# Mixing 64 x 64 matrices on the two row halves of TensorE, instead of one block-diagonal 128 x 128 product

### Which function is being tuned?

```python
def _L0_cond_ref(x, embedding, W0, b0, W1, b1, W2, b2, weight, bias_k):
    ...
    att = jax.nn.softmax((h @ W2 + b2) / T, axis=-1)          # one set of 8 weights per sample
    agg_w = jnp.einsum('bk,koi->boi', att, weight[..., 0])    # a 64 x 64 matrix per sample
    agg_b = att @ bias_k
    out = jnp.einsum('boi,bih->boh', agg_w, x) + agg_b[:, :, None]
    return out
...
x = x + _L0_ffn_ref(_L0_cond_ref(x, ...), ...)    # 1024x1024 product, gates, low-rank experts
x = x + _L1_ffn_ref(_L1_cond_ref(x, ...), ...)    # grouped convolution over 1024, then the same again
```

### What does the change do?

`mix_matrix` no longer holds a 128 x 128 block-diagonal matrix but two 64-column slots, one for even and one for odd tiles; rows 0 to 63 hold the first sample's matrix and rows 64 to 127 the second's. Each row tile of `x` is multiplied by two products of 64 rows and 64 columns, one on each half of the rows; the two write to different PSUM banks. VectorE and GpSimd write the sum straight into the slot, and ScalarE's `place_m`, the buffer `agg` and the zero fill go. The eviction reads both banks at once in pieces of 64 columns, in two operations a tile from the second tile on (before: from the fourth). The first tile is mixed in two halves of four row tiles instead of chunks of two; tile 2's chunks are no longer spread between other products.

```diff
@@ -122,8 +122,7 @@
         mixbuf = sb("mixbuf", [P, 2, MODES * C])
         mixT, prod = (mixbuf[:, i, :].rearrange("p (k o) -> p k o", k=MODES) for i in range(2))
-        agg = sb("agg", [P, C])
-        mix_matrix = sb("mix_matrix", [P, P])
+        mix_matrix = sb("mix_matrix", [P, 2, C])
@@ -151,14 +150,9 @@
         psT_flat = psT[:, :, :].rearrange("p h n -> p (h n)")
 
-        def mixed_chunk(n, c, chunks=1):
-
-            if n == 0:
-                return (psT[:, 0, 0:CH], psT[:, 1, 0:CH], psB[:, 4, 0:CH], psB[:, 5, 0:CH])[c]
-            if n < CHUNKED:
-                return psT[:, c % 2, 0:CH]
-            return psT_flat[:, c * CH:(c + chunks) * CH]
-
+        def mixed_banks(n, k):
+
+            return psB[:, 4:6, (k - KT // 2) * C:] if n == 0 and k >= KT // 2 else psT[:, :, k * C:]
@@ -238,7 +232,7 @@
         up_hi, up_lo, up_lo_pool = sem("up_hi"), sem("up_lo"), sem("up_lo_pool")
 
-        prod_ready, agg_ready, m_ready = sem("prod_ready"), sem("agg_ready"), sem("m_ready")
+        prod_ready, m_ready = sem("prod_ready"), sem("m_ready")
         modes_halved, modes_halved_pool = sem("modes_halved"), sem("modes_halved_pool")
@@ -407,7 +401,6 @@
                 last = pool.memset(iota[:, e:e + 1], float(e))
             last.then_inc(consts, 1)
-            pool.memset(mix_matrix[:, :], 0.0)
             pool.memset(stage[:, :, NW - 1:NW], 0.0).then_inc(consts, 1)
@@ -462,7 +455,7 @@
             pool.tensor_tensor(prod[:, 0:2, :], prod[:, 0:2, :], prod[:, 2:4, :], ALU.add).then_inc(modes_halved_pool, 1)
             pool.wait_ge(modes_halved_pool, 2)
-            pool.tensor_tensor(agg[:, :], prod[:, 0, :], prod[:, 1, :], ALU.add).then_inc(agg_ready, 1)
+            pool.tensor_tensor(mix_matrix[:, 1, :], prod[:, 0, :], prod[:, 1, :], ALU.add).then_inc(m_ready, 1)
             for k in LOW_W_POOL[0]:
@@ -521,13 +514,6 @@
             act.dma_start(mixT, mixw).then_inc(mix_in, 16)
 
-            def place_m(n):
-
-                act.wait_ge(agg_ready, n)
-                act.wait_ge(mixed, NC * n)
-                nc.scalar.copy(mix_matrix[0:C, 0:C], agg[0:C, :])
-                nc.scalar.copy(mix_matrix[C:P, C:P], agg[C:P, :]).then_inc(m_ready, 1)
-
             def split_y(n, layer, halves):
@@ -550,7 +536,7 @@
                 act.wait_ge(att_copied, 1)
-                act.wait_ge(agg_ready, n - 1)
+                act.wait_ge(m_ready, n)
                 for k in range(MODES):
@@ -588,7 +574,6 @@
             split_y_quarter(1)
             split_y(0, 0, range(1, 2))
-            place_m(1)
             split_w(3, 0)
@@ -603,7 +588,6 @@
                     split_y(2, 0, range(1, 2))
                     high_ht(0, 0)
-                    place_m(3)
                     return
@@ -618,8 +602,6 @@
                         act.wait_ge(b0_in, 16)
                         nc.scalar.copy(Bhi[:, 0, :], b0raw).then_inc(up_hi, 1)
-                    if lay2 == 0:
-                        place_m(n + 2)
                 elif last_of_0:
@@ -677,9 +659,9 @@
                 dve.wait_ge(prod_ready, n + 1)
-                dve.wait_ge(m_ready, n)
-                nc.vector.tensor_reduce(agg[:, :], prod.rearrange("p k o -> p o k"), AX.X, ALU.add)\
-                    .then_inc(agg_ready, 1)
+                dve.wait_ge(mixed, NC * (n - 1))
+                nc.vector.tensor_reduce(mix_matrix[:, n % 2, :], prod.rearrange("p k o -> p o k"), AX.X, ALU.add)\
+                    .then_inc(m_ready, 1)
@@ -688,22 +670,24 @@
                 j, par = divmod(n, 2)
-                at_once = 1 if n < CHUNKED else 2
+                at_once = 1 if n == 0 else 2
                 if 0 in chunks and n < 2:
                     dve.wait_ge(row_copied, n + 1)
                 elif 0 in chunks:
                     dve.wait_ge(row_loaded[par], 16 * j)
                 for c in chunks[::at_once]:
                     h = c // 2
-                    dve.wait_ge(mixed, NC * n + c + at_once)
+                    dve.wait_ge(mixed, NC * (n + 1) if n else 2 * h + 2)
                     if n:
                         dve.wait_ge(yhi_half, 2 * n + h - 1)
                         dve.wait_ge(ylo_half, 2 * n + h - 1)
                     part = slice(c * CH, (c + at_once) * CH)
                     tiles = at_once * CH // P
-                    nc.vector.tensor_tensor(Y[:, part].rearrange("p (b n) -> p b n", b=tiles),
-                                            mixed_chunk(n, c, at_once).rearrange("p (b n) -> p b n", b=tiles),
-                                            bcast(row[:, par, :], 1, tiles), ALU.add).then_inc(y_chunk, at_once)
+                    nc.vector.tensor_tensor(Y[:, part].rearrange("p (k a o) -> p k a o", k=tiles, a=2),
+                                            mixed_banks(n, c * CH // P)[:, :, 0:tiles * C]
+                                            .rearrange("p a (k o) -> p k a o", k=tiles),
+                                            bcast(row[:, par, :].rearrange("p (a o) -> p a o", a=2), 1, tiles),
+                                            ALU.add).then_inc(y_chunk, at_once)
@@ -797,9 +781,7 @@
             nc.vector.tensor_tensor(prod[:, 0:2, :], prod[:, 0:2, :], prod[:, 2:4, :], ALU.add).then_inc(modes_halved, 1)
             dve.wait_ge(modes_halved, 2)
-            dve.wait_ge(consts, 3)
-            nc.vector.tensor_tensor(mix_matrix[0:C, 0:C], prod[0:C, 0, :], prod[0:C, 1, :], ALU.add)
-            nc.vector.tensor_tensor(mix_matrix[C:P, C:P], prod[C:P, 0, :], prod[C:P, 1, :], ALU.add).then_inc(m_ready, 1)
+            nc.vector.tensor_tensor(mix_matrix[:, 0, :], prod[:, 0, :], prod[:, 1, :], ALU.add).then_inc(m_ready, 1)
             dve.wait_ge(mm_cond, 8)
@@ -965,20 +947,20 @@
             mm = nc.tensor.matmul
 
-            def mix(n, c):
-
-                if c == 0:
+            def mix(n, ks=range(KT)):
+
+                if 0 in ks:
                     wait_for_x(pe, n)
                     pe.wait_ge(m_ready, n + 1)
-                if 0 < n < CHUNKED:
-                    pe.wait_ge(y_chunk, NC * n + c - 1)
-                elif n >= CHUNKED and c == 0:
-                    pe.wait_ge(y_chunk, NC * n)
-                for t in range(2):
-                    k = 2 * c + t
-                    last = mm(mixed_chunk(n, c)[:, t * P:(t + 1) * P], x_tile(n)[:, k * P:(k + 1) * P], mix_matrix[:, :],
-                              start=True, stop=True)
-                last.then_inc(mixed, 1)
+                    if n:
+                        pe.wait_ge(y_chunk, NC * n if n > 1 else 2)
+                for k in ks:
+                    for a in range(2):
+                        own = slice(a * C, (a + 1) * C)
+                        last = mm(mixed_banks(n, k)[:, a, 0:C], x_tile(n)[own, k * P:(k + 1) * P],
+                                  mix_matrix[own, n % 2, :], start=True, stop=True)
+                    if k % 2:
+                        last.then_inc(mixed, 1)
@@ -1088,12 +1070,11 @@
             pe.wait_ge(dve_cond, 6)
             mm(arow_bank, att_turned, bias_diag[0:2 * MODES, :], start=True, stop=True).then_inc(mm_cond, 1)
-            mix(0, 0)
+            mix(0, range(KT // 2))
             pe.wait_ge(dve_cond, 7)
             for n in range(2):
                 mm(row_banks[n], one_tile(n, P), arow, start=True, stop=True).then_inc(mm_cond, 1)
-            for c in range(1, NC):
-                mix(0, c)
+            mix(0, range(KT // 2, KT))
@@ -1125,8 +1106,7 @@
                     base_part(0, 0, True)
                     base_part(0, 2, False)
-                    for c in range(NC):
-                        mix(1, c)
+                    mix(1)
                     for k in range(3, 5):
@@ -1144,14 +1124,11 @@
                     base_part(1, 4, False)
                     base_part(0, 4, True)
-                    mix(2, 0)
                     base_part(0, 5, True)
-                    mix(2, 1)
+                    mix(2)
                     base_part(0, 6, True)
-                    mix(2, 2)
                     base_part(0, 7, True, ends=True)
                     base_part(1, 5, False)
-                    mix(2, 3)
                     for k in range(6, KT):
@@ -1160,8 +1137,7 @@
                         if i == 5:
                             up(0, 0)
-                    for c in range(NC):
-                        mix(3, c)
+                    mix(3)
                     return
@@ -1187,8 +1163,7 @@
                         turn(n - 1)
                     if lay1 == 0 and n > 2 and k == MIX_AFTER:
-                        for c in range(NC):
-                            mix(n + 1, c)
+                        mix(n + 1)
                     if lay1 == 1 and k in conv_after:
```

### What does the profiler show before the change?

The page is one execution under the profiler, slowest core; times in us unless marked ns, Lnnn a source line. Parts: engine busy times, 40 slices in busy tenths (PEclk is TensorE's granted clock), DMA queues, the critical chain, the costliest instruction groups (busy, mean ns, idle before and its releaser), DMA issues.

```text
span 292.3 us, 5297 instructions; the slowest of 8 cores (291.3 to 292.3 us)
## 1 busy us (share of the span) xinstructions
PE 286.3 (98%) x1699; PEld 278.7 (95%) x1699; DVE 163.7 (56%) x522; ACT 60.9 (21%) x139; POOL 100.8 (35%) x144
## 2 busy tenths in 40 slices
PE   7999999999999999999999999999999999999995
PEld 7799998999999999999999999999999999999994
DVE  0489526775658393825376574564736537275261
ACT  2559602111302021104641001010010101001000
POOL 3198930382534374143609630030302103030210
PEclk9999999999999999999999999999999999999999
DMA  6998391646044223847662490945929267320412
GB/s 172 299 322 294 100 337 65 147 116 151 8 123 112 84 72 96 192 154 161 150 139 94 95 200 29 190 83 117 173 79 177 49 168 131 81 65 0 144 74 73
DMA packets 30187, 38.85 MB, mean 133 GB/s; under 512 B 10496, under 2 KB 21328, under 8 KB 30160
## 3 DMA queue, kind: packets, MB, share of 16 engines
q1 hardware_dynamic: 29872, 38.04, 51.0%
q10 hardware_dynamic: 288, 0.47, 0.7%
HBM read 30.11 MB, written 8.40 MB: 132 GB/s over the span
## 4 chain that ended last, share of the span: by engine, by line
PE 95%; DVE 2%; issue 2%; DVEq 0%; POOL 0%; ACT 0%; POOLq 0%; ACTq 0%
PE psB L1016 61%; PE psT L995 10%; PE psB L1042 8%; PE psB L1117 7%; PE psT L979 5%; PE psT L1049 2%; DVE Wlo L741 1%; DVE Y L704 0%; PE psB L1094 0%; DVE Ylo L726 0%; PE psB L1029 0%; PE psT L1058 0%; DVE mixbuf L796 0%; DVE outb L765 0%; ACT Yhi L547 0%
## 5 line engine op out<-in xcount | busy, mean ns | idle before, releaser
L1016 PE MATMUL psB<-Whi,Yhi 128*128 128x384 f32 (+1 forms) x336 | 82.4, 345 | 0.0
L1016 PE MATMUL psB<-Wlo,Yhi 128*128 128x384 f32 (+1 forms) x336 | 80.4, 339 | 0.0
L1016 PE MATMUL psB<-Whi,Ylo 128*128 128x384 f32 (+1 forms) x336 | 80.2, 339 | 0.0
L1016 PEld LDWEIGHTS psB<-Whi,Ylo 128*128 128x128 f32 x336 | 61.2, 188 | 0.0
L1016 PEld LDWEIGHTS psB<-Whi,Yhi 128*128 128x128 f32 x336 | 59.9, 189 | 1.4
L1016 PEld LDWEIGHTS psB<-Wlo,Yhi 128*128 128x128 f32 x336 | 61.1, 189 | 0.1
L444 POOL TENSOR_TENSOR res<-res,bias 128x256 f32<-128x256 f32 x32 | 23.0, 750 | 94.2 <-DMA res<-x_scratch 94.2
L891 DVE STREAM_TRANSPOSE HT<-weighted_low 32x32 f32<-32x32 f32 x176 | 35.6, 202 | 2.2
L765 DVE TENSOR_TENSOR outb<-psB,res 128x512 f32<-128x512 f32 (+1 forms) x33 | 20.8, 669 | 27.1 <-PE psB L1042 27.1
L422 POOL TENSOR_TENSOR Wlo<-stage,Whi 128x290 fp32r<-128x290 f32 (+1 forms) x28 | 28.2, 1041 | 15.8 <-DVE weighted_low L880 9.1
L995 PE MATMUL psT<-taps,conv_x 128*128 128x128 f32 x256 | 31.1, 275 | 0.0
(11 more groups left out here) (126 smaller groups left out, 285.8 us busy)
## 6 DMA issues: line engine op xcount, KB each, us to landing
stage<-in_l0w SPq DMA_DIRECT2D x8, 580.5 KB, 13.4
stage<-in_l1w SPq DMA_DIRECT2D x8, 580.0 KB, 9.8
x_scratch<-outb SPq DMA_DIRECT2D x8, 512.0 KB, 4.1
conv_x<-x_scratch SPq DMA_DIRECT2D x16, 256.0 KB, 7.7
res<-x_scratch SPq DMA_DIRECT2D x8, 512.0 KB, 7.2
conv_x<-x_scratch SPq DMA_DIRECT2D x16, 254.0 KB, 9.0
out<-outb SPq DMA_DIRECT2D x7, 512.0 KB, 3.9
Xraw<-in_x SPq DMA_DIRECT2D x6, 512.0 KB, 5.8
```

The lines of the kernel that those rows point to most:

```text
L1016: last = mm(psB[:, 3 * par + b, 0:cols], y, w[:, k, BANK0[b]:BANK0[b] + cols], start=(k == 0 and y is yh and w is Whi), stop=(k == KT - 1 ...
```

### What were the times without the change?

| | |
|---|---|
| time, median of 3 runs | 294.31 us (293.85 to 294.46) |
| time of the profiled execution | 293.81 us |
| its span, slowest core | 292.3 us (cores 291.3 to 292.3) |
| TensorE (PE) busy | 286.3 us, 98% |
| VectorE (DVE) busy | 163.7 us, 56% |
| ScalarE (ACT) busy | 60.9 us, 21% |
| GpSimd (POOL) busy | 100.8 us, 35% |
| mixing products (L979), share of the chain that ended last | 5% |

### What did the forecast say?

TensorE was taken to bound the kernel almost to the end. Seven blocks at 0.3 us less give 2.1 us, the front 0.6 us, together 2.7 us: 291.6 us, range 288.7 to 295.6 us.

### What happened to the run time?

Slower: a run takes 1.0% more time than it did.

The changed kernel took 297.16 us, the median of 4 runs (296.12 to 297.74), against 294.38 us for the kernel before beside it. The ratio is 1.0102, with a 95% interval of 1.0085 to 1.0118: slower by 2.8 us. The profiled execution took 296.12 us, and the spans of its cores are 293.8 to 294.3 us (before 291.3 to 292.3).

A forecast was written before the change was run, and what follows sets the result against it.

The forecast's parts named there:

- TensorE as the bound: TensorE holds 95% of the chain, busy from 60 to 120 us; mixing changes count in full, vanished ScalarE copies nothing.
- The pace of the half products: In a mixing block, 32 half-product records were estimated to take 1.2 us, against 1.78 us for sixteen records before.
- The reading behind that pace: Four preamble records of 64 moving columns on two column halves start about 0.04 us apart, closer than half of 0.111.
- The overlap of the halves: A mixing block stays near 1.78 us if the halves never overlap, and falls to about 0.9 us if fully.
- The shape changes: Two changes of tile shape per mixing block cost an estimated 0.15 us each, from 0.22 us idle before 8-row loads.
- The front: Second tile's mixing without its 0.4 us eviction wait, matrix summed in one operation, first eviction later: 0.6 us gained.
- The rival that I named: Non-overlapping weight loads set the pace: block 1.8 us plus 0.3 to 0.4, time about 296.3 us; chance of slower 0.23.

### Why was the prediction wrong?

The forecast was a gain of 2.7 us (291.6 us, from 288.7 to 295.6); the kernel became slower, from 294.4 to 297.2 us (ratio 1.0102, 1.0085 to 1.0118). The main cause is that a mixing block got no cheaper. A weight load of 128 columns takes 0.112 us of a half's time, as much as a whole record took before, so the 32 records take the 1.78 us that the 16 took, and two changes of tile shape add 0.34 us a tile. The second cause is a longer stretch at half clock in the front. Each was measured by a run of its own. With the half products only in tiles 3 to 7, the kernel before took 2.1 us more (ratio 1.0079). With the first tile alone in its new form it took 1.8 us more (ratio 1.0060). A saving of about 0.5 us in the second tile stands against them, and 0.6 us of the sum are not accounted for.

- **TensorE as the bound: right.** It holds 95% of the chain before and after, and the ScalarE copies that vanished (2.4 us of busy time between 60 and 120 us) bought nothing. Every change of a mixing block appears in the distance from tile to tile, 15.97 us before and 16.31 after.
- **The pace of the half products: this step failed.** I let a record's cost follow its moving columns, and took 1.2 us for the 32 records of a block, 0.0375 us each. The measured pace is 0.056 us, so they take 1.78 us, just as the 16 of before at 0.112 us. With the moving columns halved once more the block stayed at 1.91 us; with the loaded columns halved as well it fell to 1.05 us. So the weight loads set the pace. Before, both sides of a record cost the same: two preamble records with 128 moving and only 8 loaded columns also start 0.11 us apart. The change halves the moving side and leaves the load. This mis-sized term is 0.6 us a block, 4.1 us over seven blocks, out of 5.5 us between forecast and measurement.
- **The reading behind that pace was wrong as well.** I took four preamble records of 64 moving columns to be 0.04 us apart, from 0.48 us less a duration of 0.36. The last of them lasts 0.31 us, so they are 0.056 us apart, no closer than half of 0.111; and that core ran at half clock there (128-column products 0.21 us apart). On core 0, at full clock, the same four are 0.038 us apart, so the figure was near the right one by luck. But they load 64 columns, and the mixing products load 128.
- **The overlap of the halves: full, and still no gain.** I expected a block of about 0.9 us if the halves overlapped fully. They do: in the blocks of tiles 3 to 7 two records on the two halves, and their loads, start 7 ns apart and the next pair 0.105 us later, and with both products on the same half a block took 3.71 us instead of 1.93. What does not shrink is the time of one half for one record. The Trainium skill, "TensorEngine Tiling (Array Packing)", Tiling Modes, says that different tiles can execute weight loads and matmuls in parallel; the trace agrees.
- **Rows and columns of a load.** Loads of 64 rows and 128 columns last 0.188 us, loads of 128 rows and 128 columns 0.188 to 0.192 us, and loads of 64 rows and 64 columns 0.135 us. The Trainium skill, "TensorE: Matmul & The Clock Gate", LDWEIGHTS (loading the stationary operand), says that the columns count and the rows do not; the runs agree. By its figure, the columns divided by 1.2 in ns, I estimate 0.107 us for 128 columns and 0.053 us for 64. The times of a half for a record, 0.112 and 0.058 us at the full clock, are close to that; at half clock 128 columns took 0.21 us, and there the measurement decides.
- **The shape changes: right in kind and nearly in size.** I took 0.30 us a block from the 0.22 us idle of the load path in the preamble; measured are 0.09 us ahead of the block and 0.26 us around its end, 0.34 us in the tile distance. The Trainium skill, "TensorEngine Tiling (Array Packing)", Tiling Modes, says that changing the tiling mode drains the engine; the idle load path of 0.26 us ahead of the half products agrees. As the records gained nothing, this is the whole loss of tiles 3 to 7: 5 x 0.34 = 1.7 us. That the change of shape causes it is read from where the time lies; no run separates the two.
- **The front: this step failed.** I counted a gain of 0.6 us, for a wait on an eviction that goes and for one operation less ahead of the first product. Both came: on core 0 the first mixing product starts 0.54 us earlier (11.96 instead of 12.50 us), and the stretch from the second to the fourth tile's mixing took 0.53 us less, in spite of shape changes in it. But I did not count the clock. TensorE's granted clock, at half from 12.9 to 19.8 us before, stayed there from 12.1 to 22.4 us after, and the first 21 records of the 1024x1024 product took 6.16 us instead of 5.00. They began 0.27 us later, so that the second tile's mixing began 1.43 us later. What TensorE did differently ahead of the rise: half-row products instead of whole ones, in another order, and a pause of 0.53 us before the first of those 21 records, which waits for VectorE's `Ylo`. Filling that pause with two full products made the long stretch rarer (7 of 19 cores instead of 15 of 20) and moved the time from 297.2 to 296.2 us, with intervals that overlap. How much each of them does stays open.
- **The rival that I named was nearly the outcome, in part by luck.** It had the loads set the pace at about 1.8 us a block and the shape changes on top, and gave 296.3 us. That the loads set the pace is what the runs show. Its reason, that the loads of the two halves do not overlap, is not: they start together, and each lasts as long as before. The clock in the front was not in it. I gave slower a chance of 0.23 because the preamble's pace looked like evidence for overlap; it was a pace of smaller loads.

### What carries over to other kernels?

Cost a TensorE product by both of its sides, the moving columns and the loaded columns, and compare a rate taken from other rows only if both agree, and the clock too. Splitting a block-diagonal product over row halves halves the moving side only, so it helps only where that side is the longer one. Here both cost 0.11 us a record, and the two shape changes, 0.34 us a block, were left to pay. A mean pace does not show whether two streams take turns or run side by side; the starts of single records do. A change near a stretch at half clock can lengthen it: look at that stretch on every core before counting microseconds there. A core without a clock record shows 1.00, and then the distance between equal products tells the clock.

### What did the runs show of the hardware that was not expected?

- Float32 products on the two row halves start 7 ns apart in the blocks of tiles 3 to 7, their weight loads too, and a half takes 0.112 us for a record with 128 loaded columns whether 64 or 32 columns move, and 0.058 us with 64 loaded columns. On one half alone a record also takes 0.112 us.
- After 3.7 us blocks of half-row products on one half, the granted clock fell to half for 3.4 us although TensorE was busy throughout (mean 0.73 and 0.68 in the 5 us rows). This came behind four of the five blocks on three cores, behind three on two cores, and behind one on the other three. After the 1.93 us blocks on alternating halves it stayed at 1.00 from 66 to 81 us.
- The length of the half-clock stretch in the front took only two values, 6.8 and 10.2 us, on every core with a record in the profiled executions before, after, and with either part alone.
- Cores without a clock record ran at half clock in the front too: three records of the 1024x1024 product took 1.17 us there, against 0.69 at full clock, until about 21 us before the change, and until 24 to 25 us on such a core in two of the runs with the new first tile.
